# Graph attention: gathered key rows as three bf16 parts, added by a bf16 identity

**Profile.** One profiled execution on the slowest core, in us unless ns is written; L12 is line 12 of the kernel. 1 busy time (PEld: TensorE's weight loads), 2 busy tenths in 40 slices (PEclk: granted clock), 3 DMA queues, 4 the chain that ended last, 5 costly groups with the idle time before them and its releaser, 6 DMA issues. The chain is left out here.

```text
span 7604.8 us, 193645 instructions
## 1 busy us (share of the span) xinstructions
PE 5816.0 (76%) x46725; PEld 4891.0 (64%) x46725; DVE 4953.3 (65%) x19172; ACT 3888.9 (51%) x16071; POOL 4756.8 (63%) x5032
## 2 busy tenths in 40 slices
PE   1589999999999958999999999991455555555554
PEld 0278888888888827888888888881333333333332
DVE  3877878777877777787878787776333333333334
ACT  0368888888888835888888888883000000000002
POOL 0077676666676606777667677660677777777771
PEclk9999999999999979999999999995555555555556
DMA  5354444444444435444444444443211111111113
GB/s 127 97 156 150 146 146 149 149 147 145 149 149 148 131 114 155 150 147 146 149 149 148 145 150 149 148 146 102 78 53 53 53 53 53 53 53 53 53 53 110
DMA packets 650004, 895.06 MB, mean 118 GB/s; under 512 B 319407, under 2 KB 448343, under 8 KB 649943
## 3 DMA queue, kind: packets, MB, share of 16 engines
q0 software_dynamic: 214032, 548.99, 24.2%
q1 hardware_dynamic: 435911, 345.37, 15.4%
HBM read 824.77 MB, written 68.91 MB: 118 GB/s over the span
## 5 line engine op out<-in xcount | busy, mean ns | idle before, releaser
L930 POOL DMA_INDIRECT a_got<-source_tab,a_index x3328 | 3159.3, 949 | 1333.6 <-issue 947.6
L968 PE MATMUL a_z_ps<-rel_tabs,a_hot 128*128 128x256 bf16 x16640 | 2372.6, 273 | 58.5 <-DVE a_hot L1082 41.0
L1327 PE MATMUL s_sum_ps<-s_got,s_sel 128*128 128x129 f32 x3328 | 1148.8, 478 | 1117.6 <-DVE s_sel L1343 911.9
L1309 POOL DMA_INDIRECT s_got<-h_tab,s_index x1664 | 1579.2, 949 | 509.1 <-issue 495.6
L1327 PEld LDWEIGHTS s_sum_ps<-s_got,s_sel 128*128 128x128 f32 x3328 | 800.3, 318 | 1466.2 <-DVE acc L1353 705.5
L968 PEld LDWEIGHTS a_z_ps<-rel_tabs,a_hot 128*128 128x128 bf16 x16640 | 1457.4, 98 | 244.3 <-issue 70.1
L1353 DVE TENSOR_TENSOR acc<-acc,s_sum_ps 128x129 f32 x1664 | 482.3, 290 | 1324.4 <-PE s_sum_ps L1327 1205.4
L1102 DVE SCALAR_TENSOR_TENSOR acc<-acc,a_shrink,a_sum_ps 128x129 f32 x3328 | 1148.2, 345 | 182.8 <-PE a_sum_ps L951 22.5
L1110 DVE SCALAR_TENSOR_TENSOR a_unread<-a_z_ps,a_bend 128x128 bf16<-128x128 f32 x3328 | 813.4, 284 | 578.8 <-PE a_z_ps L977 574.6
L1057 ACT ACTIVATE a_unread<-a_z_ps 128x128 bf16<-128x128 f32 x3328 | 871.1, 267 | 581.5 <-PE a_z_ps L977 551.7
L1419 ACT ACTIVATE f_x_now<-acc 128x128 f32<-128x128 f32 x1 | 0.3, 309 | 2178.1 <-DVE acc L1444 2178.1
(11 more groups left out here) (195 smaller groups left out, 4244.3 us busy)
## 6 DMA issues: line engine op xcount, KB each, us to landing
a_row_sb<-row_tab SPq DMA_DIRECT2D x418, 512.0 KB
a_got<-source_tab,a_index POOLq DMA_INDIRECT x3328
s_got<-h_tab,s_index POOLq DMA_INDIRECT x1664, 2.5
source_tab<-n_out SPq DMA_DIRECT2D x196, 128.0 KB, 1.7
own_tab<-n_out SPq DMA_DIRECT2D x196, 64.0 KB, 1.5
m_own<-own_tab SPq DMA_DIRECT2D x28, 448.0 KB, 3.6
a_gate<-gate_tab SPq DMA_DIRECT2D x416, 8.0 KB
skip_tab<-l_other SPq DMA_DIRECT2D x1, 6272.0 KB, 23.6
```

Of the source, the lines that this page charges most:

```text
L930: pool.indirect_dma_start(got[:, g, j, :, :].rearrange("p f d -> p (f d)"), None, C.source_tab, bass.IndirectOffsetOnAxis(ap=index[:, par, ...
L968: pe.matmul(z_ps[g % 2][:, j, :], hot[:, g // 2, pack, g % 2 * GROUP + j, :], C.rel_tabs[:, n, :, :].rearrange("p f d -> p (f d)"), start= ...
L1309: pool.indirect_dma_start(got[:, g, j, 0:D], None, C.h_tab, bass.IndirectOffsetOnAxis(ap=index[:, par, n:n + 1], axis=0)).then_inc(got_in[ ...
L1327: mm = pe.matmul(sum_ps[j // 2][:, j % 2, 0:AW], sel[:, g % 2, j, :], got[:, g, j, :], start=True, stop=True)
```

**Old kernel.**

| what | before |
|---|---|
| time, median of 3 runs | 7613.03 us (7611.99 to 7614.89) |
| the profiled execution: its time, its span | 7606.68 us, 7604.8 us |
| TensorE busy over the span | 5816.0 us (76%) |
| VectorE, ScalarE busy | 4953.3 us (65%), 3888.9 us (51%) |
| GpSimd busy | 4756.8 us (63%) |

**Computes.**

```python
for l in range(2):
    xj, xi, rf = x[src], x[dst], rel_emb[edge_type]
    attn_in = concatenate([xj, rf, xi])
    h = leaky_relu(attn_in @ A1_w[l] + A1_b[l], 0.2)
    e = h @ A2_w[l] + A2_b[l]
    alpha = segment_softmax(e, dst, n)
    gate = sigmoid(edge_conf * G_w[l] + G_b[l])
    msg = (alpha * gate)[:, None] * ((xj @ Wv_w[l] + Wv_b[l]) * rf)
    x = relu(segment_sum(msg, dst, n) + x @ W0_w[l] + W0_b[l])
```

**Change tried.** The table stage now stores the key of a node as three bf16 parts (high, middle, low; 768 bytes) ahead of the float32 value (512 bytes). ScalarE rounds the high and the middle part, GpSimd subtracts for what is left and for the low part, and the stage has eight output slots for four. The gather fetches the wider row. In the attention a bf16 identity adds the three parts of two steps with three matmuls of 256 columns. The columns of the four matrices and biases are put in the order value, key, query, own.

```diff
+KEY_W = SPLITS * D // 2
+SRC_W = KEY_W + D
+SLOTS = 8
...
+            dve.tensor_copy(C.ident_b[:, :], C.ident[:, :])
...
-        out = K.sb("out", [P, 4, 4, D])
+        out = K.sb("out", [P, SLOTS, KEY_W + 4 * D])
+        key_rest = K.sb("key_rest", [P, 2, D])
...
+        def key_part(at, s):
+            return out[:, at:at + 2, s * D // 2:(s + 1) * D // 2].bitcast(BF16)
...
+            def split_key(pair, at):
+                pool.wait_ge(key_high, pair + 1)
+                waits(pool, key_low, pair)
+                pool.tensor_tensor(key_rest[:, :, :], out[:, at:at + 2, KEY], key_part(at, 0), ALU.subtract
+                                   ).then_inc(key_left, 1)
+                pool.wait_ge(key_middle, pair + 1)
+                pool.tensor_tensor(key_part(at, 2), key_rest[:, :, :], key_part(at, 1), ALU.subtract
+                                   ).then_inc(key_low, 1)
...
+            def high(pair, i, at):
+                act.wait_ge(biased, i + 4)
+                act.activation(key_part(at, 0), out[:, at:at + 2, KEY], ACT.Copy).then_inc(key_high, 1)
+
+            def middle(pair, at):
+                act.wait_ge(key_left, pair + 1)
+                act.activation(key_part(at, 1), key_rest[:, :, :], ACT.Copy).then_inc(key_middle, 1)
...
+            with act.Fori(0, quads) as quad:
+                for m in range(SLOTS // 2):
+                    i = quad * SLOTS + (2 * m + 2)
+                    pair = quad * (SLOTS // 2) + m
+                    turn(i, 0)
+                    high(pair, i - 2, 2 * m)
+                    turn(i, 1)
+                    middle(pair, 2 * m)
...
-        got = K.sb("got", [P, GPB, GROUP, 2, D])
+        got = K.sb("got", [P, GPB, GROUP, SRC_W])
...
-                            got[:, g, j, :, :].rearrange("p f d -> p (f d)"), None, C.source_tab,
+                            got[:, g, j, :], None, C.source_tab,
...
-                        for j in range(GROUP):
+                        for j in range(0, GROUP, 2):
+
                             pe.wait_ge(got_in[g * GROUP + j], k * 16 + 16)
-                            last_mm = pe.matmul(z_ps[g % 2][:, j, 0:D], C.ident[:, :], got[:, g, j, 0, :],
-                                                start=False, stop=True, skip_group_check=True)
+                            pe.wait_ge(got_in[g * GROUP + j + 1], k * 16 + 16)
+                            for s in range(SPLITS):
+                                last_mm = pe.matmul(z_ps[g % 2][:, j:j + 2, 0:D], C.ident_b[:, :],
+                                                    got[:, g, j:j + 2, s * D // 2:(s + 1) * D // 2].bitcast(BF16),
+                                                    start=False, stop=s == SPLITS - 1, skip_group_check=True)
...
-                    dve.tensor_tensor(msg[:, par, g * GROUP:(g + 1) * GROUP, 0:D], got[:, g, :, 1, :],
+                    dve.tensor_tensor(msg[:, par, g * GROUP:(g + 1) * GROUP, 0:D], got[:, g, :, KEY_W:SRC_W],
...
-        C.source_tab = dram("source_tab", [BLOCKS * P, 2 * D])
+        C.source_tab = dram("source_tab", [BLOCKS * P, SRC_W])
```

More of the change, by code:

```diff
@@ L637, in node_tables @@
         split_step = K.sem("split_step")
-        stored = [K.sem(f"stored{i}") for i in range(4)]
+        stored = [K.sem(f"stored{i}") for i in range(SLOTS)]
+        key_high = K.sem("key_high")
+        key_left = K.sem("key_left")
+        key_middle = K.sem("key_middle")
+        key_low = K.sem("key_low")
         folded = K.sem("folded")
@@ L642, in node_tables @@
         sources = C.source_tab.rearrange("(i p) d -> i p d", p=P)
+        quads = BLOCKS // SLOTS
+        assert BLOCKS % SLOTS == 2
+        V, KEY, Q, OWN = (slice(KEY_W + n * D, KEY_W + (n + 1) * D) for n in range(4))
+        def key_part(at, s):
+            return out[:, at:at + 2, s * D // 2:(s + 1) * D // 2].bitcast(BF16)
         @block.sync
@@ L646, in _, with store @@
             sp.wait_ge(cleared, 1)
-            sp.dma_start(w[:, 0, :], a1w[layer, 0:D, :]).then_inc(loaded, 16)
-            sp.dma_start(w[:, 1, :], wv[layer, :, :]).then_inc(loaded, 16)
+            sp.dma_start(w[:, 1, :], a1w[layer, 0:D, :]).then_inc(loaded, 16)
+            sp.dma_start(w[:, 0, :], wv[layer, :, :]).then_inc(loaded, 16)
             sp.dma_start(w[:, 2, :], a1w[layer, 2 * D:3 * D, :]).then_inc(loaded, 16)
             sp.dma_start(w[:, 3, :], w0[layer, :, :]).then_inc(loaded, 16)
-            sp.dma_start(bias[:, 1, :], over_partitions(row(bv[layer, :]))).then_inc(loaded, 16)
+            sp.dma_start(bias[:, 0, :], over_partitions(row(bv[layer, :]))).then_inc(loaded, 16)
             sp.dma_start(bias[:, 3, :], over_partitions(row(b0[layer, :]))).then_inc(loaded, 16)
-            def store(i, at):
+            def store(i, pair, at):
                 for n in range(2):
                     sp.wait_ge(biased, i + (n + 3))
+                    sp.dma_start(own[bass.ds(i + n, 1), :, :].rearrange("a p d -> (a p) d"),
+                                 out[:, at + n, OWN]).then_inc(stored[at + n], 16)
+                sp.wait_ge(key_low, pair + 1)
+                for n in range(2):
                     sp.dma_start(sources[bass.ds(i + n, 1), :, :].rearrange("a p d -> (a p) d"),
[L658 to L669, removed]
+                                 out[:, at + n, 0:SRC_W]).then_inc(stored[at + n], 16)
+            store(0, 0, 0)
+            with sp.Fori(0, quads) as quad:
+                for n in range(SLOTS // 2):
+                    store(quad * SLOTS + (2 * n + 2), quad * (SLOTS // 2) + (n + 1), (2 * n + 2) % SLOTS)
+            for n in range(SLOTS):
+                sp.wait_ge(stored[n], 32 * (quads + 1))
         @block.gpsimd
@@ L675, in _ @@
             pool.memset(C.node_q[:, BLOCKS, :, :], 0.0)
+            def split_key(pair, at):
[6 more added lines that the diff above has]
+                                   ).then_inc(key_low, 1)
+            split_key(0, 0)
+            with pool.Fori(0, quads) as quad:
+                for n in range(SLOTS // 2):
+                    split_key(quad * (SLOTS // 2) + (n + 1), (2 * n + 2) % SLOTS)
         @block.tensor
@@ L696, in _, with turn @@
         def _(act):
-            act.activation(x_now[:, 0, :], C.acc[:, 0, 0:D], ACT.Copy).then_inc(staged, 1)
[L698 to L706, removed]
+            def turn(i, n):
+                act.activation(x_now[:, 1 - n, :], C.acc[:, bass.ds(i + (n + 1), 1), 0:D]
+                               .rearrange("p a d -> p (a d)"), ACT.Copy).then_inc(staged, 1)
+                act.wait_ge(turned, i + (n + 1))
+                act.wait_ge(projected, i + (n + 1))
+                act.activation(xt[:, n, :], xt_ps[n][:, :], ACT.Copy).then_inc(copied, 1)
+            def high(pair, i, at):
[4 more added lines that the diff above has]
+                act.activation(key_part(at, 1), key_rest[:, :, :], ACT.Copy).then_inc(key_middle, 1)
+            act.activation(x_now[:, 0, :], C.acc[:, 0, 0:D], ACT.Copy).then_inc(staged, 1)
+            for n in range(2):
+                turn(0, n)
+            with act.Fori(0, quads) as quad:
[6 more added lines that the diff above has]
+                    middle(pair, 2 * m)
+            high(BLOCKS // 2 - 1, BLOCKS - 2, 0)
+            middle(BLOCKS // 2 - 1, 0)
         @block.vector
@@ L710, in _ @@
             dve.sem_inc(biased, 2)
-            for n in range(2):
-                dve.sem_inc(stored[2 + n], 32)
+            for n in range(2, SLOTS):
+                dve.sem_inc(stored[n], 32)
             dve.wait_ge(loaded, 96)
-            dve.tensor_tensor(w[:, 0:4:2, :], w[:, 0:4:2, :], C.a2_row[:, :].unsqueeze(1).to_broadcast([P, 2, D]),
+            dve.tensor_tensor(w[:, 1:3, :], w[:, 1:3, :], C.a2_row[:, :].unsqueeze(1).to_broadcast([P, 2, D]),
                               ALU.mult).then_inc(folded, 1)
@@ L722, in high @@
                 dve.wait_ge(biased, i + 4)
-                dve.tensor_copy(C.node_q[:, bass.ds(i, 2), 0, :], out[:, at:at + 2, 2, :]).then_inc(split_step, 1)
+                dve.tensor_copy(C.node_q[:, bass.ds(i, 2), 0, :], out[:, at:at + 2, Q]).then_inc(split_step, 1)
             def remainder(i, at):
                 dve.wait_ge(split_step, i * 2 + 1)
-                dve.tensor_tensor(rest[:, :, :], out[:, at:at + 2, 2, :], C.node_q[:, bass.ds(i, 2), 0, :],
+                dve.tensor_tensor(rest[:, :, :], out[:, at:at + 2, Q], C.node_q[:, bass.ds(i, 2), 0, :],
                                   ALU.subtract).then_inc(split_step, 1)
@@ L741, in add_bias @@
                 waits(dve, stored[at + n], used)
-                dve.tensor_tensor(out[:, at + n, :, :], out_ps[n][:, :].rearrange("p (f d) -> p f d", d=D),
-                                  bias[:, :, :], ALU.add).then_inc(biased, 1)
+                dve.tensor_tensor(out[:, at + n, KEY_W:KEY_W + 4 * D], out_ps[n][:, :],
+                                  bias[:, :, :].rearrange("p f d -> p (f d)"), ALU.add).then_inc(biased, 1)
             def emit(i, at, used):
```

(7 more changed lines are left out.)

**Effect.** New time over old: 0.9866, so faster.

The changed kernel takes 7510.52 us (median of four runs, 7509.75 to 7511.93); the kernel before took 7613.72 us beside it. The ratio is 0.9866, with a 95% interval of 0.985 to 0.9881: 103 us less. The profiled execution has a span of 7508.0 us.

A forecast was written before the change was run, and what follows sets the result against it. The prediction took TensorE to set the attention's pace, with GpSimd's gathers as the near next limit. From 7613 us it took 208 for the matmuls and added 35 for the table stages: 7440 us, range 7385 to 7515.

The forecast's parts named there:

- TensorE bounds the attention, and the matmuls free time on its path: Attention: TensorE, busy 1727 of 1800 us, sets the pace at 5.43 us per group; all time saved is on the path.
- The freed time is 0.31 us per group, 258 us in all: Last matmuls of each group: 0.97 us of float32 weight loads become 0.66 us for six wide bf16 matmuls, over 832 groups.
- The gathers are the next limit, and with it 0.25 us per group get through, 208 us: Attention: four gathers cost GpSimd 4.94 to 5.12 us per group, TensorE 5.12; 0.25 us per group counted, 208 us.
- Waits that hid behind TensorE will show, and the range is 7385 to 7515 us: Attention: TensorE and GpSimd end nearly together, so hidden waits show; 0.25 of 0.31 us per group counted; faster 0.88.
- The table stages get 35 us longer: Table stage: VectorE-bound, ScalarE has room; if the chain with GpSimd's subtractions adds 0.35 us to 98 pairs, 35 us return.
- The wider rows could lengthen the gather's issue: Gather on GpSimd: strongest way to slower, 0.24 us more each, 560 us more, 8170 us; slower in all given 0.08.

**Why the prediction was right in direction and too large in size.**

*Main cause.* The change saves 103 us because six bf16 identity matmuls per group of four steps replace eight float32 passes on TensorE, the engine that sets the pace of the attention: with the float32 identity put back into the otherwise changed kernel the time was 7635.33 us, 26 us above the kernel before. The matmuls themselves free 0.29 us per group, 243 us in all. Of that only 131 us come through, because TensorE, done earlier, waits longer for the messages that ScalarE scales ahead of the sums; and the table stages became 31 us longer. With that wait and a quarter of the gathers taken out of both kernels (the softmax weights left out of the sums, three gathers for four) the change saved 163 us. With the wait alone taken out of the changed kernel, which also shortens ScalarE's scaling, the time fell to 7403.1 us; how much of it was the wait for VectorE's weights and how much ScalarE's own work stays open.

- *TensorE bounds the attention, and the matmuls free time on its path.* Right. The attentions fell by 131 us from first to last gather, and with the float32 identity put back they took what they had taken before, to 1.5 us.
- *The freed time is 0.31 us per group, 258 us in all.* Nearly right at the matmuls. Where TensorE does not wait, the first sum of messages follows the first identity matmul of a group in 0.947 us before and in 0.655 us after: 0.29 us, 243 us for 832 groups. Not all of it was on the path. Even where neither the wait for ScalarE nor the gathers held TensorE, with the wait and a quarter of the gathers taken out of both kernels, the changed one took 7224.04 us and the kernel before 7387.22: 163 us, with the table stages 194 us, or 0.23 us per group.
- *The gathers are the next limit, and with it 0.25 us per group get through, 208 us.* This is the step that failed. The gathers' floor was priced well, 4.94 to 5.12 us per group against 5.14 where they did hold. But the changed kernel stood at 1800 us for 1371 gathers, 5.25 us per group, above that floor; with a quarter of the gathers left out it took 7499.26 us, a ratio of 0.9856 to the kernel before against 0.9866. What held it was a hand-off that the prediction did not name, though it was in the trace of before as TensorE's largest wait (65.4 us of 1800 for ScalarE's messages): a batch's weights go from TensorE to VectorE, behind VectorE's older work, to ScalarE, behind its own, and back to TensorE. At the head of a batch the first sum followed the first identity matmul in 1.90 us before and in 1.87 us after, so of that group's 0.29 us only 0.03 came through. A second wait, new, came up ahead of the third group's sums and left 0.04 us there. The other two groups of a batch won their 0.29 us whole. That is 0.66 us per batch and 137 us for 208 batches, near the 131 measured.
- *Waits that hid behind TensorE will show, and the range is 7385 to 7515 us.* They did show. But none of them was looked at or priced: 0.06 us per group was allowed, and of the 0.31 us only 0.16 came through (131 us over 832 groups). That 7510.52 us still lies inside the range, 4.5 us from its slow end, is partly luck.
- *The table stages get 35 us longer.* Right in size, 31 us. The reason given was only partly the one seen in the trace, and no run tests it: ScalarE did not have room, since it waits for VectorE and for GpSimd's subtraction (0.81 us) between its copies and delays the copies that TensorE's transposes need.
- *The wider rows could lengthen the gather's issue.* They did not in any size that counts: 966 ns in the mean against 949, a median of 946 in both.

In short: 7613 - 131 + 31 is close to the 7510.52 measured, where the forecast had 7613 - 208 + 35 = 7440.

**What to carry to other kernels.**

Before taking the whole of a pacing engine's saving, look at each wait it already has, and ask whether that wait's end moves with the engine or is fixed by a chain through others; time freed ahead of a fixed end only lengthens the wait, as at the head of a batch here (1.90 us before, 1.87 after). A floor worked out from another engine's busy time and gaps is a second limit, not the first, until the waits say so. Which change is worth its cost depends on the order: with the hand-off out of the way and all gathers in place, the kernel with the old matmuls ran in 7384.5 us and the one with the new ones in 7403.1.

**What the runs showed of the hardware that was not expected.**

Scaling 128x128 float32 values on ScalarE took 387 ns with a factor from a column in SBUF and 294 ns with a constant, 93 ns less each. The Trainium skill states in ScalarE: Activation LUTs, section What ACT_TABLE_LOAD costs, that each such operand adds about 93 ns; this case's traces agree.

A gather of 128 rows kept GpSimd about 946 ns in the median whether the rows had 512 (944), 1024 or 1280 bytes.

With a granted clock of 1.00, eight float32 passes of 128 columns held TensorE for 0.947 us up to the next matmul, and six bf16 matmuls of 256 columns for 0.655 us.
